# A fused deformable bottleneck and grouped bottleneck on eight cores: two layouts in the first 1x1, a flipped second half, a last tile in halves

## The chip, the cores and the metric

One Trainium2 chip; the same program runs on all 8 of its cores, on different data. The time is that of the slowest core, in microseconds (us) of the device. A core has a TensorE (PE, matmuls), a VectorE (DVE), a ScalarE (ACT), a GpSimd (POOL, here it only issues transfers) and a SyncE (SP, which issues most transfers); transfers run on 16 DMA engines.

## The reference

Two layers on x of 4 images, 1024 channels, 64x64 pixels, all float32:

```python
# layer 0
out = relu(frozen_bn(conv2d(x, w1), g1, b1, m1, v1))             # 1x1, 1024 -> 256
offset = conv2d(out, w_off, pad=1, bias=b_off)                   # 3x3, 256 -> 18
out = deform_conv3x3(out, offset, w2)                            # 4 corners per tap, 9 taps
out = relu(frozen_bn(out, g2, b2, m2, v2))
x1 = relu(frozen_bn(conv2d(out, w3), g3, b3, m3, v3) + x)        # 1x1, 256 -> 1024
# layer 1, 4 groups, an 8x8 mask spread over the image
out = relu(gconv1x1(x1 * m)) * m
out = relu(gconv3x3(out)) * m
y = relu(gconv1x1(out) + x1)
```

`frozen_bn` is `x * scale + shift` with `scale = g / sqrt(v + 1e-5)` and `shift = b - m * scale`, per channel.

## The kernel before

Each core makes one half (32 rows) of one image, but runs the first 1x1 over all 64 rows of it, because the deformable taps may reach anywhere. It works in two stages.

**Stage A, the table.** The image is cut into 8 tiles of 8 rows (512 pixels); `ORDER` says which tile is step n. A tile has 8 chunks k of 128 input channels. For every chunk ACT rounds the 512 pixels to the matmul type (`x_high_part`, tile `x_hi`), DVE makes the remainder (`x_low_part`, `x_lo`), and PE adds three products (hi·hi, lo weights·hi, hi·lo) for each of two output halves: 6 matmuls of 512 columns, channels on partitions. `x_hi` and `x_lo` are rings of 5 chunks. The weights are cut in the same manner, in rounds (`split_high`, `split_low`), at places that `SPLIT_AT` lists. When the tile is done, ACT applies scale, shift and ReLU out of PSUM (`mid_relu`), PE transposes 8 blocks so that pixels lie on partitions (`turn_mid`), ACT copies them (`pixels_copy`) and SP stores them four times over into `corner_table` in DRAM (`store_pixels`): a row of the table holds a pixel and the one below, so that one gather of two rows brings four corners. The tiles of the core's own half also stay on chip in `window`, channels on partitions, for the offset convolution (`offconv`, six blocks of rows), whose results become coordinates, weights and indices on DVE (`positions`, `batch_floors`, `batch_samples`).

**Stage B, the blocks.** Six blocks of 6, 6, 6, 6, 5 and 4 rows. POOL gathers the corners of each tap and 128 pixels with an indirect DMA, once every store into the table has landed. ACT and DVE weigh them (`weigh`, `interpolate`), PE transposes the sums (`turn_val`), and PE runs the taps (`tap`), `conv3` and the three grouped convolutions (`gconv1` to `gconv3`), a block behind. The 33rd row is a halo for the grouped 3x3. Outputs are stored by SP.

Each engine runs its own list in the order of the code; semaphores join the lists. So an instruction that waits holds up all that stands behind it on its engine, and SP's list of transfers is such a list too.

Second halves begin at row 31 of the image and wrap around, so both kinds of core have their rows in rising order; both write 33 rows of output, of which one is dropped.

## Time and profile before

| | |
|---|---|
| median of 3 timed runs | 493.59 us (479.4 to 506.16) |
| time of the profiled execution | 462.75 us |
| span of its slowest core (core 4), first to last instruction | 460.8 us |
| spans of its cores | 455.3 to 460.8 us |
| PE busy / DVE / ACT / POOL, share of the span | 90% / 73% / 58% / 34% |
| mean of DMA over the span | 259 GB/s |

The profiled execution is 30.84 us quicker than the median of the timed runs. Durations are read from it; around its span lie 1.95 us. Matmuls are pipelined and the end of each is modelled, so the pace of PE is read from the starts.

### The profile page before, as it was taken

The numbers are of one execution on the slowest core, as the hardware profiler recorded it, in microseconds if no ns is written. First come the engines' busy times: TensorE is split into PE (matmuls) and PEld (weight loads), VectorE is DVE, ScalarE is ACT, GpSimd is POOL, SyncE is SP. The second block draws the span as 40 slices with busy tenths as digits, with TensorE's granted clock in tenths as the row PEclk, the third lists the DMA queues.
The fourth block names the chain that finished last, engine by engine and source line by source line (L and its number), as shares of the span: only waits on it lengthen the run. The fifth ranks groups of instructions, "written<-read, shape, count | busy, mean of one in ns | idle before, by whom it ended". The sixth has DMA issues, their size and how long they took to land.

```text
span 460.8 us, 7816 instructions; the slowest of 8 cores (455.3 to 460.8 us)
## 1 busy us (share of the span) xinstructions
PE 417.0 (90%) x2745; PEld 324.9 (71%) x2745; DVE 337.5 (73%) x771; ACT 265.0 (58%) x585; POOL 158.4 (34%) x165
## 2 busy tenths in 40 slices
PE   2799999999848677699989999999999999999994
PEld 1577678787316566599778986798768876796652
DVE  2575474643148978689799999899988888899454
ACT  2464455454316545668566675877676665665443
POOL 1000000000055566457555555464544444330000
PEclk9999999999988979899999999999999999999999
DMA  7999979997579979998999999999998899972205
GB/s 206 313 332 299 303 220 289 278 236 204 128 214 317 300 233 297 296 315 281 304 289 321 279 307 293 329 309 290 274 300 267 215 265 299 319 236 88 77 24 204
DMA packets 48979, 119.26 MB, mean 259 GB/s; under 512 B 5259, under 2 KB 19979, under 8 KB 48940
## 3 DMA queue, kind: packets, MB, share of 16 engines
q0 software_dynamic: 22400, 81.27, 58.0%
q1 hardware_dynamic: 26108, 36.44, 26.1%
q10 hardware_dynamic: 432, 1.05, 0.7%
q8 instruction: 21, 0.34, 0.3%
q14 instruction: 18, 0.15, 0.2%
HBM read 101.44 MB, written 17.31 MB: 258 GB/s over the span
## 4 chain that ended last, share of the span: by engine, by line
PE 69%; DVE 10%; SPq 9%; issue 5%; ACT 4%; DMA 3%; ACTq 0%; DVEq 0%
PE psV L552 11%; PE psD L572 8%; PE psR L636 8%; PE psD L573 7%; PE psD L574 7%; DVE val L1033 4%; PE psA L595 4%; PE psA L596 3%; PE psA L600 3%; SPq L350 3%; PE psR L619 3%; DMA corner_table<-pixels 3%; SPq L368 2%; PE psA L672 2%; PE psD L520 2%
## 5 line engine op out<-in xcount | busy, mean ns | idle before, releaser
L452 POOL DMA_INDIRECT corners<-corner_table,samples x153 | 153.3, 1002 | 188.8 <-DVE val L1033 94.7
L1033 DVE SCALAR_TENSOR_TENSOR val<-corners,samples,val 128x256 f32<-128x256 f32 (+1 forms) x360 | 150.7, 478 | 17.4 <-issue 13.7
L787 ACT ACTIVATE val<-corners,samples 128x256 f32<-128x256 f32 (+1 forms) x252 | 110.9, 499 | 48.1 <-DMA corners<-corner_table,samples 35.5
L572 PE MATMUL psD<-valT_hi,w_hi 128*128 128x384 f32 (+2 forms) x216 | 79.8, 369 | 15.9 <-DVE valT_lo L1040 15.9
L552 PE MATMUL psV<-const_sb,val 128*128 128x128 f32 (+1 forms) x504 | 77.4, 278 | 7.2 <-DVE val L1033 7.1
L800 ACT ACTIVATE valT_hi<-psV 128x384 fp32r<-128x384 f32 (+2 forms) x108 | 49.5, 458 | 56.7 <-PE psV L552 47.6
L552 PEld LDWEIGHTS psV<-const_sb,val 128*128 128x128 f32 (+1 forms) x504 | 62.8, 144 | 15.0 <-issue 10.3
L896 DVE TENSOR_TENSOR x_lo<-y,x_hi 128x512 fp32r<-128x512 f32 x64 | 41.6, 687 | 41.9 <-ACT x_hi L727 41.7
L574 PE MATMUL psD<-valT_lo,w_hi 128*128 128x384 f32 (+2 forms) x216 | 71.2, 330 | 0.0
L573 PE MATMUL psD<-valT_hi,w_lo 128*128 128x384 f32 (+2 forms) x216 | 71.2, 330 | 0.0
L1040 DVE TENSOR_TENSOR valT_lo<-psV,valT_hi 128x384 fp32r<-128x384 f32 (+2 forms) x108 | 54.4, 519 | 16.3 <-ACT valT_hi L800 12.7
L572 PEld LDWEIGHTS psD<-valT_hi,w_hi 128*128 128x128 f32 x216 | 41.4, 192 | 33.8 <-DVE valT_lo L1040 22.8
L727 ACT ACTIVATE x_hi<-y 128x512 fp32r<-128x512 f32 x64 | 35.6, 628 | 13.3 <-DMA y<-in_x 13.3
L573 PEld LDWEIGHTS psD<-valT_hi,w_lo 128*128 128x128 f32 x216 | 41.7, 193 | 0.0
L574 PEld LDWEIGHTS psD<-valT_lo,w_hi 128*128 128x128 f32 x216 | 41.5, 192 | 0.0
L520 PE MATMUL psA<-x_hi,w_hi 128*128 128x512 f32 x64 | 26.7, 417 | 11.6 <-DVE x_lo L896 11.3
L636 PE MATMUL psR<-ga,gw_sb 64*64 64x320 f32 (+1 forms) x432 | 35.7, 463 | 0.4 <-DVE ga L1094 0.4
L595 PE MATMUL psA<-def_hi,w_hi 128*128 128x384 f32 (+2 forms) x96 | 33.2, 350 | 0.0
L596 PE MATMUL psA<-def_hi,w_lo 128*128 128x384 f32 (+2 forms) x96 | 30.5, 323 | 0.0
L825 ACT ACTIVATE y<-y,bn_shift 128x384 f32<-128x384 f32 (+2 forms) x48 | 26.4, 582 | 6.1 <-DVE y L1062 6.1
L1062 DVE SCALAR_TENSOR_TENSOR y<-psA,bn_scale,y 128x384 f32<-128x384 f32 (+2 forms) x48 | 26.8, 576 | 3.8 <-PE psA L600 3.6
L520 PE MATMUL psD<-x_hi,w_hi 128*128 128x512 f32 x64 | 26.3, 411 | 0.7 <-DVE x_lo L896 0.3
(110 smaller groups left out, 510.8 us busy)
## 6 DMA issues: line engine op xcount, KB each, us to landing
y<-in_x SPq DMA_DIRECT2D x15, 1024.0 KB, 15.2
corner_table<-pixels SPq DMA_DIRECT2D x32, 256.0 KB, 6.6
out<-y SPq DMA_DIRECT2D x12, 384.0 KB
out<-y SPq DMA_DIRECT2D x12, 320.0 KB
raw<-in_w POOLq DMA_DIRECT2D x6, 512.0 KB, 8.5
corners<-corner_table,samples POOLq DMA_INDIRECT x153
y<-in_x SPq DMA_DIRECT2D x3, 256.0 KB, 7.5
gw_sb<-in_gw SPq DMA_DIRECT2D x1, 576.0 KB, 10.1
```

The source lines that it names most:

```text
L452: nc.gpsimd.indirect_dma_start(corners[0:parts, n % GS, :], None, cells, bass.IndirectOffsetOnAxis(ap=index.bitcast(U32), axis=0),).then_i ...
L520: pe.matmul(banks[m][:], w1_hi[:, k, chunk], hi, start=k == 0, stop=False)
L552: mm = pe.matmul(psV[m][:, t * P:t * P + parts], val[0:parts, g % 2, sum_of(t, corner), m * P:(m + 1) * P], ident[0:parts, 0:parts], is_tr ...
L572: pe.matmul(psD[o][:, 0:px], w2_hi[:, m, k, chunk], hi, start=k == 0 and m == 0, stop=False)
L573: pe.matmul(psD[o][:, 0:px], w2_lo[:, m, k, chunk], hi, start=False, stop=False)
L574: mm = pe.matmul(psD[o][:, 0:px], w2_hi[:, m, k, chunk], lo, start=False, stop=last)
L595: pe.matmul(ps, w3_hi[:, k, chunk], hi[:, k, 0:px], start=k == 0, stop=False)
L636: mm = pe.matmul(rows_of(psR[half][to:to + 64, 0:rows * IMG]), gw2_sb[part, slot, j, :], ga[part, e % 2, slot, above + ky:above + ky + row ...
L787: nc.scalar.activation(val[0:parts, g % 2, sum_of(t, corner), :], corners[0:parts, n % GS, corner * CMID:(corner + 1) * CMID], ACT.Copy, s ...
L800: nc.scalar.activation(valT_hi[:, m, 0:px], psV[m][:, 0:px], ACT.Copy).then_inc(valT_ready, 1)
L1033: v.scalar_tensor_tensor(total, corners[0:parts, slot, corner * CMID:(corner + 1) * CMID], sample(h, corner, t, k)[0:parts], total, ALU.mu ...
L1040: v.tensor_tensor(valT_lo[:, m, 0:px], psV[m][:, 0:px], valT_hi[:, m, 0:px].bitcast(F32), ALU.subtract).then_inc(valT_rest, 1)
```

## The change

All cores now have the half that they own at the top of their local image: for a second half the host turns the rows upside down, turns the kernels of the 3x3 convolutions with them, and a constant of +1 or -1 (`direction`) turns the sign of the vertical offsets (`turn_woff`, one step in `batch_norms`). The wrap in the indices goes away, and only 32 rows are written. The last block writes 4 rows where it wrote 5.

The tiles of the other half (far tiles: steps 0, 2, 4 and 7) are made with pixels on partitions: `x_hi` and `x_lo` are the stationary operands and the weights stream, 12 matmuls of 256 columns a chunk. They need no transpose. Scale and shift now differ along the free dimension, so they are loaded as rows that are broadcast over the partitions (2 transfers of 256 KB), put together on DVE (`row_variance`, `row_norms`), and applied by DVE (`scale_pixels`: two products out of PSUM and a sum for each half of a tile), and ACT only does the ReLU (`pixels_relu`).

The last tile is far and is done in two halves of 256 pixels, whose input goes to buffers of its own (`end_half`, one of them the buffer of the raw weights). The very last stores are two on SP and two on ACT. `offconv(0)` and its coordinates move from step 2 and 3 to steps 5 and 6. `x_lo` has a ring of 4.

```diff
-ORDER = [7, 0, 1, 6, 5, 4, 2, 3]
+ORDER = [4, 0, 5, 1, 6, 2, 3, 7]
...
+            load_x(1, 2)
+            sp.dma_start(rows_in[:], bn_row[0:2].partition_broadcast(P)).then_inc(rows_loaded, 16)
+            sp.dma_start(rows_more, bn_row[2:4].partition_broadcast(P)).then_inc(rows_loaded, 16)
+            load_x(2, 2)
...
+            sp.wait_ge(x_low, chunk_no(END, KC // 2, 0))
+            sp.sem_inc(sp_waits, 1)
+            sp.dma_start(end_half[0][:, 0:KC // 2], x[END, :, KC // 2:KC, HALF_PX:PIX]).then_inc(end_in, 16)
+            store_pixels(6)
+            store_pixels(END, range(0, 2))
+            store_pixels(END, range(2, TILES), [0])
...
+            def far_chunk(n, k, half):
+
+                c = chunk_no(n, k, half)
+                tiles = range(2 * half, 2 * half + 2) if n == END else range(TILES)
+                for t in tiles:
+                    at = (t - tiles[0]) * P
+                    hi, lo = x_hi[:, c % XR, at:at + P], x_lo[:, c % XL, at:at + P]
+                    to = far_bank(n, t)
+                    pe.matmul(to, hi, w1_hi[:, k, :], start=k == 0, stop=False)
+                    pe.matmul(to, hi, w1_lo[:, k, :], start=False, stop=False)
+                    mm = pe.matmul(to, lo, w1_hi[:, k, :], start=False, stop=k == KC - 1)
+                mm.then_inc(chunk_done, 1)
...
+                        if n == 2 and k == 0:
+                            pixels_relu(0, 0)
+                            pixels_relu(0, 1)
+                        if n > 1 and half == 0 and k == 4 and not OWN_TILES[n - 1]:
+                            pixels_relu(n - 1, 0)
+                            pixels_relu(n - 1, 1)
...
+            act.wait_ge(pixels_ready, 2 * N_A)
+            for dy in range(2):
+                to, px = stored_rows(ROWS * ORDER[END] + 4, END % 2, range(2, TILES), 1, dy)
+                act.dma_start(to, px).then_inc(table_stored[END % 2], 16)
...
+            def scale_pixels(n, half):
+
+                dve.wait_ge(chunk_done, chunk_no(n, KC, half if n == END else 0))
+                if FAR_BEFORE[n]:
+                    dve.wait_ge(pixels_ready, 2 * max(i for i in range(n) if not OWN_TILES[i]) + half + 1)
+                for t in (2 * half, 2 * half + 1):
+                    v.tensor_tensor(scaled[:, half, (t % 2) * CMID:(t % 2 + 1) * CMID], far_bank(n, t), row_gamma, ALU.mult
+                                    ).then_inc(scaled_free, 1)
+                dve.wait_ge(scaled_free, TILES * FAR_BEFORE[n] + 2 * half + 2)
+                both = scaled[:, half, :].rearrange("p (t c) -> p t c", t=2)
+                v.tensor_tensor(both, both, row_beta.unsqueeze(1).to_broadcast([P, 2, CMID]), ALU.add
+                                ).then_inc(scaled_sum, 1)
...
+            def row_norms():
+
+                dve.wait_ge(rows_root, 1)
+                row_link(v.reciprocal(row_var, row_var))
+                row_link(v.tensor_tensor(row_gamma, row_gamma, row_var, ALU.mult))
+                row_link(v.tensor_tensor(row_mean, row_gamma, row_mean, ALU.mult))
+                row_link(v.tensor_tensor(row_beta, row_beta, row_mean, ALU.subtract))
...
+                        if (n, k) == (1, 1):
+                            row_variance()
+                        if (n, k) == (1, 4):
+                            batch_norms()
+                        if (n, k) == (1, 5):
+                            row_norms()
```

How it stands in the engines' lists, at three places. On DVE, in the second tile (step 1), before:

```order
L985 RECIPROCAL scratch<-scratch 128x12 [waits bn_root]
L986 TENSOR_TENSOR bn_scale<-scratch,bn_sb 128x12 [waits bn_steps]
L987 TENSOR_TENSOR scratch<-bn_scale,bn_sb 128x12 [waits bn_steps]
L988 TENSOR_TENSOR bn_shift<-bn_sb,scratch 128x12 [waits bn_steps]
L990 TENSOR_TENSOR const_sb<-const_sb,boff_sb 128x72 [waits bn_steps]
L896 TENSOR_TENSOR x_lo<-y,x_hi 128x512 [waits x_high,bn_steps]
```

and now, in the same tile, from its sixth chunk to the work on the first tile's result (`scaled`):

```order
L1061 RECIPROCAL scratch<-scratch 128x256 [waits rows_root]
L1062 TENSOR_TENSOR rows_in<-rows_in,scratch 128x256 [waits rows_steps]
L1063 TENSOR_TENSOR scratch<-rows_in,scratch 128x256 [waits rows_steps]
L1064 TENSOR_TENSOR rows_in<-rows_in,scratch 128x256 [waits rows_steps]
L1014 TENSOR_TENSOR x_lo<-y,x_hi 128x512 [waits chunk_done,x_high,rows_steps]
L1014 TENSOR_TENSOR x_lo<-y,x_hi 128x512 [waits chunk_done,x_high]
L1023 TENSOR_TENSOR scaled<-psA,rows_in 128x256 [waits chunk_done]
```

The row scales and the work on a finished far tile now stand between the remainders that PE waits for.

On ACT, where the third tile (step 2) begins, before:

```order
L746 ACTIVATE pixels<-psV 128x512 [waits turned] x2
L727 ACTIVATE x_hi<-y 128x512 [waits chunk_done,x_in1_1] x2
L727 ACTIVATE x_hi<-y 128x512 [waits chunk_done,x_in2_0] x2
L737 ACTIVATE window<-psD,bn_shift,bn_scale 128x512 [waits chunk_done] x2
L727 ACTIVATE x_hi<-y 128x512 [waits chunk_done,x_in2_0] x2
```

and now:

```order
L823 ACTIVATE x_hi<-y 128x512 [waits chunk_done,x_in1_1] x4
L849 ACTIVATE pixels<-scaled 128x512 [waits scaled_sum] x2
L823 ACTIVATE x_hi<-y 128x512 [waits chunk_done,x_in2_0] x2
L828 ACTIVATE window<-psD,bn_shift,bn_scale 128x512 [waits bn_steps,chunk_done] x2
L823 ACTIVATE x_hi<-y 128x512 [waits chunk_done,x_in2_0] x2
```

The first tile's pixels moved from the middle of step 1 to ahead of the first chunk of step 2.

On SP, the last transfers of stage A, before:

```order
L404 DMA y<-in_x 128x8x64
L368 DMA corner_table<-pixels 64x4x256 [waits pixels_ready]
L368 DMA corner_table<-pixels 64x4x256 x3
L368 DMA corner_table<-pixels 64x4x256 [waits pixels_ready]
L368 DMA corner_table<-pixels 64x4x256 x3
```

and now:

```order
L448 DMA raw<-in_x 128x4x256 [waits weights_split]
L448 DMA raw<-in_x 128x4x256
L449 DMA y<-in_x 128x8x64
L406 DMA corner_table<-pixels 64x4x256 [waits pixels_ready]
L406 DMA corner_table<-pixels 64x4x256 x3
L453 DMA raw<-in_x 128x4x256 [waits x_low]
L406 DMA corner_table<-pixels 64x4x256 [waits pixels_ready]
L406 DMA corner_table<-pixels 64x4x256 x3
L406 DMA corner_table<-pixels 64x2x256 [waits pixels_ready]
L406 DMA corner_table<-pixels 64x2x256 x3
```

A part of the last tile's input (L453) is loaded only when chunks 0 to 3 of its first half have been used up.

## Rows read from the trace of the kernel before

**Rows 1.** Windows: stretch, its length, busy time per engine, granted clock, DMA share, GB/s.

```profile
136.00:142.00 6.00, 3.47 (x22) 2.36 (x26) 4.13 (x12) 3.29 (x9) 2.62 (x3) 0.53 0.98 302
...
200.00:300.00 100.00, 98.08 (x687) 81.50 (x686) 89.33 (x206) 70.18 (x161) 56.46 (x56) 1.00 0.97 302
```

**Rows 2.** ACT in order of time at tile ends: start, length, line, [idle before, releaser].

```profile
103.32 1.45 ACT L737 ACTIVATE window<-psA,bn_shift,bn_scale 128x512 f32<-128x512 f32 x2 [2.73 <-PE psA L522]
...
115.45 1.45 ACT L737 ACTIVATE window<-psD,bn_shift,bn_scale 128x512 f32<-128x512 f32 x2 [3.77 <-PE psD L522]
117.65 1.08 ACT L746 ACTIVATE pixels<-psV 128x512 f32<-128x512 f32 x2 [0.75 <-PE psV L471]
```

**Rows 3.** PE at the third tile's first matmul and the fourth after it, 512 columns.

```profile
37.05 0.39 PE L520 MATMUL psA<-x_hi,w_hi 128*128 128x512 f32 x1
...
37.96 0.39 PE L521 MATMUL psA<-x_hi,w_lo 128*128 128x512 f32 x1
```

**Rows 4.** PE in order of time in the last block's taps, 256 columns.

```profile
430.12 0.28 PE L572 MATMUL psD<-valT_hi,w_hi 128*128 128x256 f32 x1
430.24 0.28 PE L573 MATMUL psD<-valT_hi,w_lo 128*128 128x256 f32 x1
```

**Rows 5.** Weight loads of PE at the same place.

```profile
430.12 0.19 PEld L573 LDWEIGHTS psD<-valT_hi,w_lo 128*128 128x128 f32 x1
430.24 0.19 PEld L574 LDWEIGHTS psD<-valT_lo,w_hi 128*128 128x128 f32 x1
```

**Rows 6.** The chain of waits: one tile's transposes, and an input transfer's issue.

```profile
6.95 0.59 SPq L350
...
72.27 0.87 PE psV L471 x8
```

**Rows 7.** DVE by line and shape up to 140 us: count, busy us, mean ns, idle before.

```profile
L891 DVE TENSOR_TENSOR w_lo<-raw,w_hi 128x1024 fp32r<-128x1024 f32 x7 | 8.5, 1220 | 0.0
L885 DVE CAST w_hi<-raw 128x1024 fp32r<-128x1024 f32 x7 | 4.8, 687 | 0.0
...
L891 DVE TENSOR_TENSOR w_lo<-raw,w_hi 128x256 fp32r<-128x256 f32 x1 | 0.4, 426 | 0.0
...
L985 DVE RECIPROCAL scratch<-scratch 128x12 f32<-128x12 f32 x1 | 0.2, 220 | 0.0
...
L986 DVE TENSOR_TENSOR bn_scale<-scratch,bn_sb 128x12 f32<-128x12 f32 x1 | 0.2, 171 | 0.0
```

**Rows 8.** DVE in order of time in the second tile.

```profile
24.17 0.22 DVE L985 RECIPROCAL scratch<-scratch 128x12 f32<-128x12 f32 x1
...
25.04 0.23 DVE L990 TENSOR_TENSOR const_sb<-const_sb,boff_sb 128x72 f32<-128x72 f32 x1
...
32.98 2.50 DVE L896 TENSOR_TENSOR x_lo<-y,x_hi 128x512 fp32r<-128x512 f32 x4 [1.45 <-ACT x_hi L727]
```

**Rows 9.** DMA issue at 6.95 us (second half of tile 1): KB, us to landing.

```profile
y<-in_x SPq DMA_DIRECT2D x1, 1024.0 KB, 20.0
```

**Rows 10.** ACT at the first chunk of the second tile.

```profile
22.90 1.15 ACT L727 ACTIVATE x_hi<-y 128x512 fp32r<-128x512 f32 x2 [2.59 <-DMA y<-in_x]
```

**Rows 11.** SP's stores of the last three tiles: ns min/median/max, first and last start.

```profile
L368 SPq DMA_DIRECT2D corner_table<-pixels x12: 575/826/3204, 98.6 to 121.0; - x12
...
DMA to landing us min/median/max: 3.1/4.6/8.8
```

**Rows 12.** POOL and PE in order of time where stage B begins.

```profile
126.52 1.03 POOL L452 DMA_INDIRECT corners<-corner_table,samples  x1 [55.60 <-DVE scratch L948]
...
138.53 2.64 PE L552 MATMUL psV<-const_sb,val 128*128 128x128 f32 x10 [6.42 <-DVE val L1033]
```

**Rows 13.** The chain of waits at the very end.

```profile
446.06 2.92 PE psR L636 x40
...
449.72 2.36 PE psR L636 x32
...
454.09 3.25 ACT y L831 x8
```

More of the change, by code:

```diff
@@ L74 @@
 XR = 5
+XL = 4
 GS = 7
@@ L1018, in _ @@
+            scale_pixels(END, 1)
             positions(1)
@@ L1196 @@
     gw1 = np.ascontiguousarray(T(L1["w1"].reshape(4, 64, 2, P), 3, 0, 2, 1).reshape(P, KC, 64)[:, CHUNKS])
-    gw2 = T(L1["w2"].reshape(2, 2, 64, 64, TAPS), 0, 3, 1, 4, 2).reshape(P, 2, TAPS, 64)
+    gw2 = [T(taps(upright(L1["w2"], half)).reshape(2, 2, 64, 64, TAPS), 0, 3, 1, 4, 2).reshape(P, 2, TAPS, 64)
+           for half in range(2)]
     w = T(L1["w3"].reshape(2, 2, 256, 64), 0, 3, 1, 2)
```

429 lines of the change are left out of this document (259 added, 170 removed).

## The prediction

> **What bounds the kernel now.** I read the page first, for the shares of busy time in the table above; they are means over two stages, so the windows come next. In stage B PE is busy 98.08 of 100 us while the DMA share is 0.97 [rows 1]: both are full, and nothing in the change touches the work there but for the very end. Stage B therefore moves as a whole with the time at which its first gather can start, 126.52 us, and PE's first transpose of gathered values comes 12.0 us after that, at 138.53, after an idle 6.42 us [rows 12]. So the question is when the last store of the table lands.
>
> In stage A the tile ends are read from ACT, which waits for the last chunk of each: 103.32 and 115.45 us [rows 2], 12.13 us a tile. PE alone explains that. Matmuls of 512 columns start 0.227 us apart (four in 0.91 us [rows 3]), and 48 of them make 10.9 us. The tile's eight transposes are 0.87 us on the chain [rows 6], and I put the remainder up to 12.13 with them: 1.24 us for a tile's turn. Stage A is bound by PE from the third tile (first matmul at 37.05 us [rows 3]) to the last matmul at 115.4 us, and every wait that PE gets there delays stage B by as much.
>
> **The change, part by part.** The sum is for the first gather, then for the end.
>
> *1. The row scales, +6.4 us at the start of the third tile.* DVE's list gets a wait for the scale rows behind the second tile's second chunk. The transfer ahead of them in SP's list is the second half of tile 1, issued at 6.95 [rows 6] and landed 20.0 later [rows 9], at 26.95 us; the first half landed when ACT went on at 22.90 [rows 10]. So a 1 MB transfer takes 4.05 us here, and 0.5 MB more would take 2.0 at that pace and little if it runs beside the others; I take 1.5, so the rows are there at 28.4 us (27.3 to 29.5). From there DVE works in a line, since each remainder that PE waits for stands behind something new. One `x_low_part` takes 0.60 us in a row of four (2.50 us with the last one's 0.69 [rows 8]); there are six until the end of the tile, 3.6. The weights' cut is 0.60 and 1.14 us when it runs into the next instruction (0.69 and 1.22 alone [rows 7]). `row_variance` is taken as 0.35. `batch_norms` was 1.10 us from 24.17 to 25.27 [rows 8] and gets a sixth step: 1.3. `row_norms` has three products of 128x256 at 0.43 [rows 7] and a reciprocal over 256 elements. No row shows that. The reciprocal of 12 elements took 220 ns where a product of 12 took 171 [rows 7], 4 ns more per element, so that 256 of them lie between 0.43 (no extra) and 1.45 us; I take the upper end, because the row that is nearest shows the extra, and with 0.2 for the waits between the four it makes 2.95. `scale_pixels` is four products out of PSUM at 0.43, two sums of 128x512 at 0.69 [rows 8], and gaps: 3.2. Together 13.1 us. ACT's list then has `pixels_relu` ahead of the third tile's first chunk: 0.55 for the second half of it (two such copies in 1.08 [rows 2]), 0.57 for `x_high_part` [rows 10] and 0.70 for its remainder. The third tile's first matmul thus comes at 28.4 + 15.0 = 43.4 instead of 37.05. Bounds: +4.2 with a cheap reciprocal and rows at 27.3, +7.5 with rows at 29.5.
>
> On the reciprocal the Trainium skill ("VectorE: DVE Perf Modes") says that the divide repeats 8 times; at 0.96 GHz ("Trainium Kernel Development and Optimization", NeuronCore Architecture) 256 elements would be 2.1 us, an estimate, and the term would be +7.1. The row of 12 elements, 49 ns above a product, is about half of that.
>
> *2. Far chunks, +1.9 us.* 12 matmuls of 256 columns, each with its own weight load. In the last block's taps such matmuls start 0.12 us apart [rows 4], with a load for each at the same pace [rows 5]. So a chunk is 1.44 us against 1.36. For the 24 chunks of steps 2, 4 and 7 that is +1.9; steps 0 and 1 lie inside term 1.
>
> *3. Turns, -2.25 us.* From step 2 on there are four turns instead of six, at 1.24 each: -2.5. The new turn of the edge is two transposes of 0.11 [rows 6]: +0.25. `offconv(0)` costs the same at its new place.
>
> *4. The last tile in halves, +2.8 us.* A half chunk is 0.72 us on PE, while what interrupts ACT keeps its size. At the third half chunk `mid_relu` takes 1.45 [rows 2] and the rounding and the remainder of 256 columns some 0.8 after it, against 1.44 of PE's work in stock: +0.8. The second half's first chunk waits for both of its loads, and the later one is issued only after the fourth half chunk is used up, some 3 us into the tile. 512 KB must land within the 4.8 us or so that the first half lasts on; at 4.05 us per MB, 2.0 for half of one, on top of the 3.1 to 4.6 us that a store of 256 KB takes to land [rows 11], I expect 5.5 to 6, and ACT and DVE need another 0.8: +2.0, with 0 to 4 as bounds.
>
> The last matmul so moves by 6.4 + 1.9 - 2.25 + 2.8 = +8.85 us, to 124.3.
>
> *5. From the last matmul to the first gather, -3.1 us.* Now: `mid_relu`, turn, copy, four stores on SP, of which the last is issued at 121.0 [rows 11], and 5.5 us later the first gather starts [rows 12]; 11.1 us in all. Then: `scale_pixels` of a half (0.43 + 0.43 + 0.69 and a wait, 1.6), the ReLU 0.55, and two stores on each of two queues, the last one issued at about 3.0 us and half as large; with 5.0 us behind it, 8.0. Bounds 6.3 to 9.5.
>
> The Trainium skill ("DMA: Bandwidth & Descriptors", Issuing engines are not separate DMA queues) holds that all issuers share the same 16 DMA engines and only issue time is saved. By it the second queue is worth two issues, 1.15 to 1.65 us at the 575 to 826 ns [rows 11], and no faster landing; the 5.0 above would not shrink further.
>
> PE is not late for that: `offconv(1)` to `offconv(4)` take it some 14 us behind the last matmul as before, and first values come 8.0 + 12.0 us behind it.
>
> *6. The end, -1.9 us.* The last block's 72 matmuls of `gconv2` take 2.92 + 2.36 us [rows 13]; they run in pairs, 0.147 us for 320 columns, and with 256 at the 0.12 of [rows 4] 36 pairs save 0.95. Eight ReLUs in 3.25 [rows 13] lose about a seventh, 0.45. The masked copy, the last `gconv3`, one sum, the zeroing of a row that goes away, and the last transfer give another 0.5.
>
> Sum: 8.85 - 3.1 - 1.9 = **+3.85 us**, on 462.75 us 466.6, or 0.8%. With every bound at its low end it is -2.2, at its high end +8.6.
>
> The transfers that feed steps 3 to 6, weighed against the lists of SP, all issue 8 us or more ahead of their use; I cost them at nothing. If that cover is gone, the price is the wait of PE one for one.
>
> **Rivals.**
>
> *The scales cost nothing.* If the rows land beside tile 1 and PE never runs dry in the second tile, the third begins when PE is through with 16 chunks: 37.05, less a turn of 1.24, plus eight far chunks at 0.08, 36.4 us. For it: PE's stock of three chunks covers 4 us. Against it: 13 us of DVE work with six remainders in it, while PE needs only 11. It gives 3.85 - 6.4 - 0.6 = -3.2 us, 459.6.
>
> *The clock falls in the new waits (slower).* Where PE had been idle for 6.42 us, the six us that follow have a granted clock of 0.53 [rows 1, 12], so nearly all at the lower of the two levels, 1.2 GHz. The waits of term 1 are pieces of 0.5 to 2.8 us, that of term 4 some 2 us. If each of the two longest is enough to bring that stretch on, each costs 6 times 0.47, 2.8 us: +9.5 us, 472.2, slower by 2.05%. It decides from a wait somewhere between nothing and 6.4 us; these rows do not say where.
>
> *Weight loads come out into the open (slower).* In far chunks the stationary side is the fresh activation, not a weight that lies there. If its load (0.11 us by the transposes, 0.87 for eight [rows 6]) did not hide behind the matmul before, a matmul would take 0.23 instead of 0.12, a chunk 2.75, and 32 chunks +42 us: 508. Against it stand [rows 4, 5], where activations stream and loads hide; a transposed block, with an activation as the stationary side, also takes 0.11 in all. The Trainium skill ("TensorE: Matmul & The Clock Gate", Part 3, What overlaps and what doesn't) has it that loads overlap running matmuls only when their row groups differ, which they don't here; by that rule this rival holds, and the rows say otherwise.
>
> *More than 2% faster.* Even the first rival with an even half boundary and a hand-over of 6.3 us gives -7.8, so this needs something that I don't see.
>
> **How the numbers follow.** Forecast 0.60, scales for nothing 0.20, clock 0.14, loads 0.02, something faster 0.04. A change of 2% is about what a measurement of this kernel can tell from no change, as its timed runs spread by more. Faster by over 2%: 0.05. Slower by over 2%: the two rivals, less the half of the clock's that stays just within, and the top of the forecast: 0.15. Within: 0.80. These are of like with like.
>
> The time itself depends on the execution that it is set against. Four of before are shown, 462.75, 479.4, 493.59 and 506.16; their median is 486.5, which is 1.4% under the median of the timed three. With +3.85 it makes 490. The range has to hold a time from any of these levels: from 462.75 - 4.8, a little under the first rival, to 506.16 + 2, **458 to 508**. The forecast's own range at one level is -2.2 to +8.6 us.
>
> **What would show it.** PE's first matmul of step 2 at 43.4 us with about 2.8 us of idle time before it that ACT's `x_hi` ends; far matmuls 0.12 us apart; a wait of some 2 us for the `raw` transfer in the middle of the last tile; last matmul at 124.3; first gather 8 us after it; the last part from the end of the last block's taps shorter by 1.9. I am wrong if the third tile starts before 41 or after 45, if stage B no longer moves with the first gather, or if a far chunk takes more than 1.5 us.

## The result, and the profile after

| | before | after |
|---|---|---|
| median of the runs, us | 486.5 (four runs, 461.82 to 506.16) | 476.48 (four runs, 471.07 to 525.27) |
| profiled execution, us | 462.75 | 473.43 |
| mean span of the eight cores in it, us | 457.8 | 464.3 |
| ratio of like runs | | 1.0161, 95% interval 1.0084 to 1.0239 |

The kernel became slower by 1.6%; 0.8% was forecast, which is just under the interval. The medians run the other way because some runs of either kernel have a pair of cores that is tens of us late; the ratio, here and below, leaves those runs out. The two profiled executions alone are 2.3% apart. The time is that of the slowest core, so the first view of the changed kernel is the span of every core:

```profile
core 0: 462.2 us, clock 0.980
core 1: 458.8 us, clock 0.975
core 2: 463.4 us, clock 0.981
core 3: 458.9 us, clock 0.988
core 4: 463.1 us, clock 0.982
core 5: 471.6 us, clock 0.972
core 6: 465.6 us, clock 0.975
core 7: 470.9 us, clock 0.972
```

Before, all eight lay between 455.3 and 460.8 us. Cores 0 to 3 lost 3.95 us on their mean, as much as the forecast has; cores 5 and 7 lost over 13. So there are two questions: whether the terms hold on the quiet cores, and what happens to the others. A table by stage, made from PE's and POOL's rows of both traces (mean of eight cores, us), gives the places:

| stretch | forecast | before | after | moved by |
|---|---|---|---|---|
| start to third tile's first matmul | +6.4 | 35.9 | 46.6 | +10.7 |
| from there to the last matmul of stage A | +2.45 | 78.0 | 80.2 | +2.2 |
| last matmul to first gather | -3.1 | 11.5 | 7.15 | -4.35 |
| first to last gather, cores 0 to 3 | 0 | 282.8 | 279.8 | -3.0 |
| first to last gather, cores 4 to 7 | 0 | 284.4 | 287.5 | +3.1 |
| last gather to the end | -1.9 | 48.8 | 46.7 | -2.1 |

The forecast was read on core 4, whose third tile began later than the mean before; on that core it moved from 37.05 to 45.77, by 8.7.

**The second tile.** DVE in order of time on core 5 (start, length, line, what it does, in brackets the idle time before and who ended it):

```profile
31.62 0.29 DVE L1056 TENSOR_SCALAR scratch<-scratch 128x256 f32<-128x256 f32 x1 [6.90 <-DMA scratch<-in_bn_row]
...
37.52 1.74 DVE L1061 RECIPROCAL scratch<-scratch 128x256 f32<-128x256 f32 x1
...
45.96 1.29 DVE L1014 TENSOR_TENSOR x_lo<-y,x_hi 128x512 fp32r<-128x512 f32 x2 [1.21 <-ACT x_hi L823]
```

PE on the same core, its waits up to the third tile:

```profile
32.70 0.79 PE L583 MATMUL psD<-x_hi,w_hi 128*128 128x512 f32 x1 [5.49 <-DVE x_lo L1014]
...
41.42 0.50 PE L583 MATMUL psD<-x_hi,w_hi 128*128 128x512 f32 x1 [1.42 <-DVE x_lo L1014]
...
46.80 0.36 PE L596 MATMUL psA<-w_hi,x_hi 128*128 128x256 f32 x1 [2.36 <-DVE x_lo L1014]
```

The chain is the one that was forecast, row by row: from the rows' landing to the third tile 15.2 us on every core (15.0 forecast). The landing is late: 31.62 instead of 28.4, and 29.9 to 33.4 over the cores. These rows answer to [rows 3, 8].

**The clock.** Windows of the changed kernel (columns as in [rows 1]): core 5 in the second tile, then cores 0 and 1 where the third begins, at 48.45 and 45.10 us:

```profile
26.00:40.00 14.00, 8.51 (x30) 6.23 (x28) 8.07 (x16) 3.13 (x6) 0.53 (x1) 0.76 1.00 322
...
48.00:52.00 4.00, 3.55 (x18) 3.58 (x19) 3.53 (x6) 3.54 (x7) 0.00 (x0) 0.57 1.00 319
...
45.00:49.00 4.00, 3.90 (x32) 3.93 (x33) 3.52 (x5) 3.80 (x7) 0.00 (x0) 1.00 1.00 279
```

From 26 to 40 us, the second tile with its waits, the granted clock is 0.76 on five cores and 0.88 on cores 3, 4 and 7. In the third, core 0 is mostly at the lower level, 1.2 GHz, behind a wait of 2.37 us, and core 1 is not, behind one of 2.38. The third tile takes 14.9 to 15.0 us on cores 0, 2, 4 and 6 and 13.5 on the four others: the clock's rival came true at 1.5 us on half of the cores.

**Far chunks** (core 5, matmuls and weight loads, as [rows 4, 5]):

```profile
48.07 0.28 PE L597 MATMUL psR<-w_lo,x_hi 128*128 128x256 f32 x1
48.19 0.28 PE L598 MATMUL psR<-w_hi,x_lo 128*128 128x256 f32 x1
```

```profile
48.07 0.19 PEld L598 LDWEIGHTS psR<-w_hi,x_lo 128*128 128x128 f32 x1
48.19 0.19 PEld L596 LDWEIGHTS psA<-w_hi,x_hi 128*128 128x128 f32 x1
```

0.12 us each, with a load of a fresh activation behind every matmul: the loads stay hidden. The Trainium skill ("TensorE: Matmul & The Clock Gate", Part 3, What overlaps and what doesn't) has it that they hide only between different row groups; this trace, where all take 128 rows and start 0.12 us apart, says otherwise.

**The hand-over.** ACT at the end of stage A on core 5, and POOL's first gather (as [rows 2, 12]):

```profile
118.81 0.42 ACT L823 ACTIVATE x_hi<-end_x 128x256 fp32r<-128x256 f32 x1 [0.50 <-DMA raw<-in_x]
...
127.91 0.63 ACT L849 ACTIVATE pixels<-scaled 128x512 f32<-128x512 f32 x1 [4.28 <-DVE scaled L1027]
128.57 1.45 ACTq L891 DMA_DIRECT2D corner_table<-pixels  x2
```

```profile
133.27 1.00 POOL L504 DMA_INDIRECT corners<-corner_table,samples  x1 [56.05 <-DMA corner_table<-pixels]
```

In the middle of the last tile ACT waits 0.50 us for the second half's load, and PE not at all (0.6 us at most, on core 4). The last matmul is at 126.08, so the first gather starts 7.2 us behind it.

**The first gathers on a late core.** In the kernel before, the fourth offset convolution was half done when the first gather started. PE and POOL on core 5:

```profile
124.07 3.39 PE L493 MATMUL psR<-window,woff_sb 128*32 128x384 f32 x36
125.64 1.00 POOL L452 DMA_INDIRECT corners<-corner_table,samples  x1 [55.67 <-DVE scratch L948]
```

Now the two start together. All engines on core 5, some of the rows (`remote`: the profile shows the waiting engine's release, but not who made it):

```profile
133.28 3.39 PE L553 MATMUL psR<-window,woff_sb 128*32 128x384 f32 x36
...
136.60 0.55 PE L564 MATMUL psR<-const_sb,offs 128*128 128x128 f32 x3
...
139.05 1.18 PE L553 MATMUL psA<-window,woff_sb 128*32 128x315 f32 x5 [0.18 <-issue]
...
140.55 1.17 PE L553 MATMUL psA<-window,woff_sb 128*32 128x315 f32 x4 [0.32 <-issue]
...
142.78 1.50 PE L553 MATMUL psA<-window,woff_sb 128*32 128x315 f32 x8 [1.06 <-issue]
...
143.58 0.49 ACT L856 ACTIVATE offs<-psR 128x384 f32<-128x384 f32 x1 [9.64 <-remote]
143.59 0.38 DVE L1093 TENSOR_REDUCE batch_scratch<-psR 128x54 f32<-128x216 f32 x1 [6.38 <-remote]
...
147.04 1.21 POOL L504 DMA_INDIRECT corners<-corner_table,samples  x1 [5.49 <-DVE val L1204]
```

The same on core 1:

```profile
134.90 0.55 PE L564 MATMUL psR<-const_sb,offs 128*128 128x128 f32 x3
...
135.54 0.49 ACT L856 ACTIVATE offs<-psR 128x384 f32<-128x384 f32 x1 [3.31 <-PE psR L564]
135.55 0.38 DVE L1093 TENSOR_REDUCE batch_scratch<-psR 128x54 f32<-128x216 f32 x1
...
141.16 1.21 POOL L504 DMA_INDIRECT corners<-corner_table,samples  x1 [1.16 <-DVE val L1204]
```

DVE's read of the turned offsets (L1093) needs PE's three transposes. On core 1 it follows them by 0.65 us; on core 5 by 6.99, and in those 7 us PE issues the next offset convolution in pieces, with gaps for which the profile shows no cause. DVE's list stands still, the corners are not summed, and the eighth gather starts 13.8 us behind the first (9.5 on core 1). A second such stop of 4 us follows at 152 us, and core 5 needs 291.6 us from first to last gather. I call this a late update of PE.

From 200 to 300 us [rows 1] has 98.08 us of PE and 0.97 of the DMA engines; core 5 is still a little lower after the late start:

```profile
200.00:300.00 100.00, 94.86 (x635) 80.66 (x633) 87.11 (x201) 68.61 (x158) 53.03 (x56) 0.98 0.94 296
```

**The end**, the three pieces of the chain that answer to [rows 13]:

```profile
458.82 2.39 PE psR L727 x40
461.95 1.93 PE psR L727 x32
...
465.65 2.73 ACT y L947 x8
```

They are 0.53, 0.43 and 0.52 us shorter; I had 0.95 for the first two and 0.45 for the third.

### The profile page after: what moved, and what is told of

Read it like the earlier page. It is cut to its first block, busy times and chain, and to the rows that moved or that the text cites. A ratio compares the mean times of both kernels' runs of the same rounds, so it can differ in the third digit from the quotient of the medians.

```text
span 471.6 us, 8263 instructions; the slowest of 8 cores (458.8 to 471.6 us)
## 1 busy us (share of the span) xinstructions
PE 421.3 (89%) x2907; PEld 337.9 (72%) x2907; DVE 350.3 (74%) x805; ACT 261.4 (55%) x586; POOL 154.8 (33%) x165
## 3 DMA queue, kind: packets, MB, share of 16 engines
q1 hardware_dynamic: 27230, 36.44, 25.5%
## 4 chain that ended last, share of the span: by engine, by line
PE 63%; DVE 15%; DMA 8%; issue 5%; ACT 3%; SPq 2%; another core or an unknown queue 2%; POOL 1%; ACTq 0%; DVEq 0%; POOLq 0%
PE psV L642 9%; PE psD L663 7%; PE psR L727 7%; PE psD L664 6%; PE psD L665 6%; DVE val L1204 6%; DMA scratch<-in_bn_row 4%; PE psA L686 4%; PE psA L691 3%; PE psA L687 3%; PE psR L710 3%; PE psA L763 2%; DVE valT_lo L1211 2%; DMA corners<-corner_table,samples 2%
## 5 line engine op out<-in xcount | busy, mean ns | idle before, releaser
L504 POOL DMA_INDIRECT corners<-corner_table,samples x153 | 149.7, 978 | 198.9 <-DVE val L1204 107.2
L663 PE MATMUL psD<-valT_hi,w_hi 128*128 128x384 f32 (+2 forms) x216 | 80.2, 372 | 13.9 <-DVE valT_lo L1211 13.0
L1211 DVE TENSOR_TENSOR valT_lo<-psV,valT_hi 128x384 fp32r<-128x384 f32 (+2 forms) x108 | 54.3, 518 | 21.0 <-ACT valT_hi L916 13.9
L1014 DVE TENSOR_TENSOR x_lo<-y,x_hi 128x512 fp32r<-128x512 f32 x56 | 36.7, 687 | 27.4 <-ACT x_hi L823 23.3
L823 ACT ACTIVATE x_hi<-y 128x512 fp32r<-128x512 f32 x56 | 31.5, 624 | 17.5 <-DMA y<-in_x 14.5
L727 PE MATMUL psR<-ga,gw_sb 64*64 64x384 f32 (+2 forms) x432 | 34.7, 454 | 0.5 <-DVE ga L1263 0.4
L596 PE MATMUL psA<-w_hi,x_hi 128*128 128x256 f32 x64 | 19.8, 310 | 11.1 <-DVE x_lo L1014 11.0
L583 PE MATMUL psD<-x_hi,w_hi 128*128 128x512 f32 x48 | 20.2, 421 | 8.9 <-DVE x_lo L1014 8.9
```

What stands on the lines that cost most here:

```text
L504: nc.gpsimd.indirect_dma_start(corners[0:parts, n % GS, :], None, cells, bass.IndirectOffsetOnAxis(ap=index.bitcast(U32), axis=0),).then_i ...
L663: pe.matmul(psD[o][:, 0:px], w2_hi[:, m, k, chunk], hi, start=k == 0 and m == 0, stop=False)
L727: mm = pe.matmul(rows_of(psR[half][to:to + 64, 0:rows * IMG]), gw2_sb[part, slot, j, :], ga[part, e % 2, slot, above + ky:above + ky + row ...
L1211: v.tensor_tensor(valT_lo[:, m, 0:px], psV[m][:, 0:px], valT_hi[:, m, 0:px].bitcast(F32), ALU.subtract).then_inc(valT_rest, 1)
```

## The experiments

All of them start from the changed kernel. My theory of the loss was two things: the scale rows cost the third tile more than forecast, and late updates of PE lengthen stage B on some cores. The rivals stand in each expectation. Where no ratio to the kernel before is given, none is on record. What the profiled executions gave (us; means of eight cores, medians for "to first gather"; in the last two columns the longest value and the range over the cores, without six cores that need over 297 us from first to last gather):

| kernel | second tile | third tile | last matmul | to first gather | first gather to first value, longest | first to last gather |
|---|---|---|---|---|---|---|
| before | 23.4 | 35.9 | 113.9 | 11.5 | 12.0 | 282.1 to 285.6 |
| after | 25.0 | 46.6 | 126.8 | 7.1 | 13.7 | 279.3 to 291.9 |
| after, again | 25.0 | 47.3 | 127.8 | 7.1 | 13.5 | 279.8 to 287.9 |
| norms last | 25.9 | 42.8 | 124.6 | 7.2 | 13.5 | 281.8 to 288.9 |
| early rows | 28.2 | 44.5 | 125.1 | 7.1 | 13.7 | 281.1 to 293.2 |
| rows by PE | 24.1 | 37.0 | 120.9 | 7.2 | 13.7 | 280.8 to 292.9 |
| ReLU later | 24.3 | 37.2 | 118.5 | 7.1 | 13.6 | 281.1 to 292.9 |
| ReLU last | 24.2 | 37.1 | 118.6 | 7.1 | 13.9 | 283.4 to 294.9 |
| one queue | 24.5 | 46.5 | 128.6 | 9.1 to 9.7 | 13.7 | 280.6 to 292.4 |
| swapped | 25.8 | 47.4 | 129.6 | 7.2 | 13.5 | 279.7 to 288.6 |
| held | 25.3 | 46.8 | 128.7 | 14.9 | 11.5 | 281.4 to 288.0 |
| held less | 25.1 | 46.5 | 127.0 | 11.7 | 11.3 | 280.6 to 285.4 |
| rows by PE, held | 24.7 | 37.9 | 119.5 | 11.7 | 10.8 | 278.6 to 288.8 |
| few offsets | 25.5 | 47.4 | 127.9 | 7.1 | 11.0 | 280.0 to 296.0 |

### The scale rows

**Norms last.**

```diff
-                        if (n, k) == (1, 1):
+                        if (n, k) == (1, 6):
                             row_variance()
...
-                        if (n, k) == (1, 5):
-                            row_norms()
+                            if (n, k) == (1, 7):
+                                row_norms()
                             if n and k == (7 if n == 1 else 2) and not OWN_TILES[n - 1]:
                                 scale_pixels(n - 1, 0)
```

> The changed kernel with one thing moved: in the second tile DVE asks for the scale rows behind the seventh chunk instead of the second, the root of the rows stands behind ACT's seventh chunk, and the products of the scales stand behind the eighth chunk, right ahead of scale_pixels. Theory (DVE's list stands still for the rows, and PE starves behind it): the wait of 6.9 us on DVE shrinks to 2 us or less, and the second tile's remainders run through. From rows landed at 31.6 us: 0.3 for the variance, 0.6 for the root, 1.3 for the last chunk, 3.2 for the scales, 2.8 for the scaling, 0.6 for the ReLU, 1.3 for the third tile's first chunk give its first matmul at about 41.7 instead of 46.8 us; the first gather comes 5 us earlier, and cores 0 to 3 end 5 us earlier, at a median of about 455.6. Rival (it is the length of the chain from the landing on, wherever the wait stands): third tile at 45 us or later, first gather within 2 us of the changed kernel's. Rival (the clock that fell behind the wait costs as much as the wait): a gain of 7 us or more.

DVE on core 4 no longer waits for the rows:

```profile
31.00 0.28 DVE L1057 TENSOR_SCALAR scratch<-scratch 128x256 f32<-128x256 f32 x1
...
32.95 1.75 DVE L1062 RECIPROCAL scratch<-scratch 128x256 f32<-128x256 f32 x1
```

PE there waits once, at the third tile:

```profile
41.03 0.55 PE L596 MATMUL psA<-w_hi,x_hi 128*128 128x256 f32 x1 [5.92 <-DVE x_lo L1015]
```

The third tile comes at 42.8 on the mean (41.7 expected): at 41.0 to 41.2 on cores 1, 2, 4 and 7, but still at 45.1 to 45.4 on cores 0, 5 and 6, whose second tile began late, as the first rival had it. The last matmul is 5 us earlier than in the swapped kernel on the same chip. So standing in line for the rows cost 3.8 of the 10.7 us on the mean, 5.5 on the early cores; the chain itself is the larger part. The four runs took 493.84 to 520.86 us.

**Early rows.**

```diff
+            sp.dma_start(rows_in[:], bn_row[0:2].partition_broadcast(P)).then_inc(rows_loaded, 16)
+            sp.dma_start(rows_more, bn_row[2:4].partition_broadcast(P)).then_inc(rows_loaded, 16)
             load_x(1, 2)
-            sp.dma_start(rows_in[:], bn_row[0:2].partition_broadcast(P)).then_inc(rows_loaded, 16)
-            sp.dma_start(rows_more, bn_row[2:4].partition_broadcast(P)).then_inc(rows_loaded, 16)
```

> The changed kernel with the loads of the scale rows issued ahead of the second tile's instead of behind them; nothing else moves. Theory (the landing of the rows sets the third tile's start): the rows are there by 22 us, DVE's wait of 6.9 us for them is gone; the second tile starts 1.5 to 2 us later (0.5 MB ahead of it), and with 15 us of DVE work from there, half of which runs while x lands, the third tile comes at 40 to 41 us instead of 46.6; first gather 5.5 us earlier. Rival (what is won on the rows is lost on the second tile, as both share the same transfers): third tile at 44 us or later.

The rival won: the second tile starts 3.2 us later, the third only 2.1 earlier, and the ratio to the kernel before is 1.0249 (1.0105 to 1.0393). It prices the load: 0.5 MB of broadcast rows cost the tile behind it 3.2 us. In the changed kernel the rows landed at 31.62 against 28.4: I had 1.5 for this price, so it explains 1.7 us of that; the second tile's later start, 1.6 us, is the rest.

**Rows by PE.** No row is loaded. The columns of `bn_scale` and `bn_shift`, which are there anyway, are spread by a matmul.

```diff
+            def row_norms():
+
+                for i, column in enumerate((bn_scale, bn_shift)):
+                    for m in range(MC):
+                        v.tensor_scalar(rows_more[:, i, m * P:(m + 1) * P], ident, column[:, m:m + 1], None, ALU.mult
+                                        ).then_inc(rows_steps, 1)
...
+                        if n == 1 and k == 2:
+                            pe.wait_ge(rows_steps, 5)
+                            pe.matmul(psV[0][:], ones, rows_more.rearrange("p i c -> p (i c)"), start=True, stop=True
+                                      ).then_inc(rows_root, 1)
...
+                        if n == 1 and k == 5:
+                            act.wait_ge(rows_root, 1)
+                            nc.scalar.activation(rows_in[:].rearrange("p i c -> p (i c)"), psV[0][:], ACT.Copy
+                                                 ).then_inc(rows_loaded, 1)
```

> The changed kernel with its scale rows made on the chip instead of loaded: DVE multiplies the identity by the two columns of bn_scale and of bn_shift (four products of 128x128), one matmul of ones by these spreads them over the partitions, ACT copies the 512 columns; no row is loaded, no root or reciprocal of 256 elements is left, and scale_pixels of the first tile stands behind the sixth and seventh chunk of the second. Theory (term 1, the scale rows, is all of what the third tile loses): PE has no wait over 1.5 us between the second tile's first matmul and the third's, which comes at 36 to 37.5 us on the mean of the cores (35.9 in the kernel before, 46.6 in the changed one); the last matmul at 116 to 118, the first gather at 123 to 125, and on the cores without late updates spans of 450 to 454 us, 1 to 1.5% below the kernel before. Rival (the third tile waits for tile 1's transfers and the weights' cut as well): third tile at 40 us or later, spans at 455 or more.

PE on core 1, the spreading matmul (1.02 us) and the third tile's first:

```profile
27.29 1.02 PE L613 MATMUL psV<-scratch,scaled 128*128 128x512 f32 x2
...
35.73 0.28 PE L595 MATMUL psA<-w_hi,x_hi 128*128 128x256 f32 x1
```

The third tile is at 37.0, as expected: the scale rows, with their load, their work on DVE and the place of the scaling, were all but 1.1 us of that term. But the last matmul came only at 120.9, 3 us or more too late, and the profiled execution took 469.76 us, with a mean of 460.0 over the cores where the kernel before has 460.3 on that chip (450 to 454 expected on cores without late updates). ACT on core 3 has the reason, which I had not foreseen:

```profile
59.90 1.15 ACT L852 ACTIVATE pixels<-scaled 128x512 f32<-128x512 f32 x2 [9.88 <-DMA corner_table<-pixels]
```

The ReLU that refills `pixels` waits for the first tile's stores, which lie in SP's list behind the loads of the fourth and fifth tile. In the changed kernel everything ran ten us later and the stores had landed.

**ReLU later, ReLU last.** Two kernels that move that ReLU away:

```diff
-                        if n > 1 and half == 0 and k == 4 and not OWN_TILES[n - 1]:
+                        if n > 1 and half == 0 and k == (7 if n == 3 else 4) and not OWN_TILES[n - 1]:
```

> The kernel with its rows made by PE, and pixels_relu of the third tile moved in ACT's list from behind the fourth chunk of the fourth tile to behind its seventh. In the kernel with rows by PE, ACT stood up to 9.9 us there for the stores of the first tile, which lie behind 4 MB of loads, and PE ran dry for 1.1 to 6.1 us. Theory (that wait took back what the rows had given): the fourth tile takes 12.4 us on the mean of the cores instead of 16.6, the last matmul comes at 116 to 117.5 instead of 120.9, the first gather 7.2 later; cores without late updates of PE end at a mean of 455 to 457 us where the kernel before has 460, and the whole is 0 to 1% faster than before, as the slowest core may still be one with late updates. Rival (the stores are late for the next use too): a wait of 3 us or more for them behind the seventh chunk, last matmul at 119 or later.

```diff
+                        if (n, k) == (4, 1):
+                            pixels_relu(2, 0)
+                            pixels_relu(2, 1)
-                        if n > 1 and half == 0 and k == (7 if n == 3 else 4) and not OWN_TILES[n - 1]:
+                        if n > 3 and half == 0 and k == 4 and not OWN_TILES[n - 1]:
```

> The kernel with rows by PE, with pixels_relu of the third tile moved on to behind the first chunk of the fifth tile. Behind the seventh chunk of the fourth tile ACT still waited 3.3 us for the stores. Theory (that is the last thing the stores hold up): no wait of ACT for a store over 1 us, the fourth tile at 12.4 to 13.5 us, the last matmul at 117 to 118 on the mean of the cores, cores 0 to 3 at a mean of 454.5 to 456.5 us, 0.8 to 1.2% under the kernel before on the same chip, and the kernel within 1% of it either way by its slowest core. Rival (PE's pause of 2 us in the fourth tile is DVE's, by the weights' cut and the scaling): last matmul as before the move, 118.5.

With the first, ACT still waits behind the seventh chunk (core 1):

```profile
57.52 1.15 ACT L852 ACTIVATE pixels<-scaled 128x512 f32<-128x512 f32 x2 [3.24 <-DMA corner_table<-pixels]
```

With the second it does not (core 0), and PE pauses all the same, for DVE:

```profile
59.62 1.15 ACT L852 ACTIVATE pixels<-scaled 128x512 f32<-128x512 f32 x2
```

```profile
57.17 0.50 PE L582 MATMUL psD<-x_hi,w_hi 128*128 128x512 f32 x1 [1.66 <-DVE x_lo L1022]
```

The first move gained 2.4 us of the last matmul's time (1.0 to 2.5 less than expected), the second nothing: there the rival was right, and the remaining pause, 1.1 to 2.9 us over the cores, is the weights' cut and the scaling in DVE's list. ReLU last is the best kernel: its ratio to the kernel before is 1.0004 (0.995 to 1.0057), the mean of its cores 458.2 us against 460.1 on the same chip, its slowest core 464.0 against 463.7. That rests on the three quickest of its thirteen runs; its profiled execution, with core 5 at 470.0, took 471.89 us and is not among them. ReLU later had 1.0151 (1.0062 to 1.0239; 0 to 1% faster expected) on another chip with nearly the same stage A; the two differ by their slowest cores alone.

### The hand-over

**One queue.**

```diff
-            store_pixels(END, range(2, TILES), [0])
+            store_pixels(END, range(2, TILES))
...
-            act.wait_ge(pixels_ready, 2 * N_A)
-            for dy in range(2):
-                to, px = stored_rows(ROWS * ORDER[END] + 4, END % 2, range(2, TILES), 1, dy)
-                act.dma_start(to, px).then_inc(table_stored[END % 2], 16)
```

> The changed kernel with the last two stores of the table back on SP's queue behind the other two. By my term 5 (issue time is what the second queue saves) the last store is issued 1.2 to 1.6 us later, and the first gather comes 8.1 to 8.5 us behind the last matmul instead of 6.9; every core ends 1.2 to 1.6 us later. Rival (all stores share the same 16 engines and the landing sets the time): the first gather moves by less than 0.4 us.

9.1 to 9.7 us on cores 2 to 7 instead of 7.1, so the second queue is worth 2.0 to 2.6 us, more than expected; the rival is out. Cores 0 and 1, whose last matmul came at 133 us, had 7.8. In the rows of cores 2 to 5 the last store is issued 4.5 us behind the last matmul instead of 3.2, and the gather starts 4.7 to 5.2 us behind that instead of 3.9. The Trainium skill ("DMA: Bandwidth & Descriptors", Issuing engines are not separate DMA queues) holds that only issue time is saved; that is 1.3 us of it, and on these cores the other 0.8 to 1.3 was landing.

### Late updates

**Held, and held less.** The first gather waits for the fifth or the fourth offset convolution.

```diff
+            pool.wait_ge(offconv_done, 5)
             pool.sem_inc(pool_waits, 1)
             n = 0
```

> The changed kernel with its first gather held until PE is through with the fifth offset convolution. Theory (on cores 4 to 7 the semaphore updates of PE come late by 2.5 to 6.6 us when gathers run beside the offset convolutions, and that is what cores 5 and 7 lose): first gather 6 to 7 us later on all cores, but no update of PE late by more than 1.5 us there, first to last gather on cores 5 and 7 down from 291.7 to about 278 us, and their spans at 464 to 466 us, no longer above cores 0 to 3, which come to 464 to 469. Rival (the delay belongs to the start of the gathers on these cores whatever PE does): the delays stay, first to last gather on cores 5 and 7 stays over 287 us, and their spans rise to 475 or more.

> The changed kernel with its first gather held until PE is through with the fourth offset convolution (the held kernel waited for the fifth). Theory (a gather beside the offset convolutions makes PE's updates late): the first gather comes 10.5 to 11 us behind the last matmul, as far as in the kernel before; late updates of PE remain, but one of up to 5 us per core instead of two, and first to last gather stays under 286 us on every core of an undisturbed pair. Rival (any offset convolution beside the gathers costs the same): some core has its first value 13.4 us or more behind its first gather, and 287 us or more from first to last gather.

Held less (4 in the place of 5), core 5: DVE reads the turned offsets ahead of the first gather, which starts at 140.80, and the eighth gather is 11.6 us behind the first:

```profile
140.31 0.38 DVE L1094 TENSOR_REDUCE batch_scratch<-psR 128x54 f32<-128x216 f32 x1
```

```profile
152.38 0.94 POOL L505 DMA_INDIRECT corners<-corner_table,samples  x1 [3.31 <-DVE val L1205]
```

Neither kernel has a core with a first value later than 11.5 us. Held, the first gather came 7.8 us later rather than 6 to 7, a core reached 288 us from first to last gather, and the whole is 1.028 (1.0193 to 1.0367) of the kernel before, so its spans missed the expectation (465.9 to 482.8 us where 464 to 469 was expected); held less stays under 286 on every core, as expected, but its first gather comes 4.5 us later: its one run took 475.13 us, as long as the changed kernel beside it (475.75).

**Swapped.** The halves of an image change cores.

```diff
-        image, half = divmod(core, 2)
+        image, half = core // 2, 1 - core % 2
```

> The changed kernel with the two halves of each image given to each other's core: the second, upside-down half runs on cores 0, 2, 4 and 6. Theory (it is what the second half does, its mirrored order or its data): the long spans move to cores 4 and 6 (469 to 472 us), and cores 5 and 7 come to 462 to 466. Rival (it is the place on the chip, whatever runs there): cores 5 and 7 stay at 468 to 472, 5 us or more above cores 4 and 6.

Neither answer: cores 5 and 7 have 283.9 and 282.6 us from first to last gather, core 3 has 288.0 with a first value at 13.5, core 4 288.6 without one. So the loss is not the work of the second half, and not fixed to cores 5 and 7. The ratio is 1.0116 (1.0031 to 1.0201).

**After, again**

> The changed kernel as it is, beside the others: on cores without late updates a mean span 3 to 5 us above the kernel before, on the slowest core of an undisturbed run 7 to 10 us; first gather 7.1 us behind the last matmul. If the long spans belong to a die whose records are incomplete and not to cores 5 and 7, they may show on other cores here.

In its run of 475.75 us the mean of the cores is 465.9 us against 460.3 of the kernel before on that chip (5.6 more where 3 to 5 was expected), its slowest 473.9 against 464.6. Core 5 again has a first value at 13.5.

**Few offsets.**

```diff
                 for n, (m, j, group) in enumerate(OFF_MM):
+                    if b >= 3 and n >= 4 and n not in last.values():
+                        continue
```

> The changed kernel with 28 of the 36 matmuls left out of each offset convolution from the fourth on, so that PE has 8 short ones there instead of 36 (the offsets of blocks 3 to 5 are partial sums; the number and size of the gathers stay). Theory (PE's dense offset convolutions beside the first gathers make its updates late): the first gather still comes 7.1 us behind the last matmul, but no update of PE is late by more than 1.5 us; first value under 12 us behind the first gather on every core of an undisturbed pair (13.5 on cores 5 and 7 of the changed kernel), first to last gather under 286 us everywhere, and the slowest core of an undisturbed run at 462 to 467 us, no more than 5 us above the mean of the cores. Rival (it is the start of the gathers on these cores, whatever PE does): first values at 13.4 us and 287 us or more from first to last gather on one or two cores.

Half of the theory holds: the longest first value is 11.0 us. But cores 0, 6 and 7 still need 288 to 296 us from first to last gather, and the slowest core is at 478.8 us where 462 to 467 was expected; on core 7 the excess over core 5 comes behind the eightieth gather (4.5 us there, 14.6 at the end). As the offsets differ here, other addresses are read, so this says little on the rest.

**Rows by PE, held.** ReLU later with the hold of held less.

```diff
+            pool.wait_ge(offconv_done, 4)
             pool.sem_inc(pool_waits, 1)
             n = 0
```

> The same with its first gather held until PE is through with the fourth offset convolution. First gather 11.7 us behind the last matmul instead of 7.2, so 4.5 us more on cores without late updates; no first value 13 us or more behind the first gather, and no stretch from first to last gather over 286 us. Theory (the slowest core is made by late updates): slowest core of an undisturbed run 460 to 464 us, 0 to 4 us less than without the hold, and the spread over the cores falls from 12 us or so to 6 to 8. Rival (the spread comes from stage A, from when x lands): the same spread, and 4 us slower than without the hold.

No late first value, but 288.8 us on core 5, and the slowest core at 467.9 (mean of the two quickest runs; 460 to 464 expected) against 469.4 without the hold (of the three quickest): 1.5 us, no more than it scatters. The spread over the cores stays at 12 us in the profiled execution, as the rival had it. Holding is no cure.

**What these runs have in common.** In the fourteen profiles 15 cores have a first value 12.7 us or more behind the first gather; they need 290.6 us on average from first to last gather, the other 91 need 283.8. But eight of the 91 need 288.0 to 296.0 us too, so a late first value is not the only way to a long stage B. All 15 lie on the die (cores 0 to 3 in three profiles, 4 to 7 in the others) whose records are incomplete: in the changed kernel's profile cores 0 to 3 have some 6430 semaphore updates each, cores 4 to 7 4957 to 5087. No core of the kernel before, of a held kernel or of few offsets is among them. In all 15 the first gather starts between 0.9 us before and 0.1 us after PE begins the fourth offset convolution; in the kernel before it starts 1.5 to 1.6 us after that, and where it does so 0.7 us or more after (on cores 2 and 3 of one queue, on that die, 1.9 to 2.0) no first value is late. So a late first value was seen only where the first gather meets the start of a full offset convolution, and on that die; most but not all cores there have one, and what links the two is not shown. Whether it would come without the recording could not be tried, and which resource PE waits for stays open.

## Why the prediction was wrong, point by point

- **The size of the whole** is off: 0.8% forecast, 1.6% measured. On the mean of the eight profiled cores the time moved by 6.5 us instead of 3.85, and term 1 alone is 4.3 us off. On cores 0 to 3 the sum came out, +3.95 against +3.85 us, but by luck: their last matmul came 13.4 us later where I had 8.85, and a hand-over and a stage B that were 1.3 and 3.0 us shorter than forecast made up for it.
- **Term 1, mis-sized.** The step "so the rows are there at 28.4 us (27.3 to 29.5)" failed: 31.62, above my upper bound, as 0.5 MB of broadcast rows cost 3.2 us (early rows) where I took 1.5. The second tile itself began 1.6 us later, which I had not counted. The 15.0 us from there held (15.2), with a reciprocal of 1.74 instead of 1.45; by the estimate of 2.1 from the Trainium skill ("VectorE: DVE Perf Modes", First, the fixed hardware budget) I would have been too high by about as much. That it is the rows, rows by PE shows; load, norms and the place of the scaling changed there together.
- **Terms 2 to 4 held in the sum (+2.2 for +2.45), not one by one.** Far matmuls at 0.12 were right. `mid_relu` cost the last tile 0.87 (0.8 forecast); the half boundary, for which I had 2.0, cost 0.6 us at most, as the load landed in 3.96 us on core 5 instead of 5.5 to 6: I had put 2.0 for its transfer on top of a store's whole time to landing, in which a transfer is counted already. Unforeseen were 1.13 us in the fourth tile, DVE's scaling, and, but for a rival, the clock in the third.
- **Term 5 was mis-sized the good way**: -4.35 for -3.1. The last store was issued at 3.2 (3.0 forecast), but landed and was seen in 3.9 instead of 5.0.
- **Term 6**: -2.1 for -1.9.
- **"Stage B therefore moves as a whole with the time at which its first gather can start"** is the other step that failed, and on the slowest cores the dearer one. On cores 0 to 3 it became 3.0 us shorter, within the 279.3 to 286.2 that this program shows in its two profiles on cores without a late first value; on cores 5 and 7 it became 8.5 us longer, with late updates of PE at its start: their first values come 3.1 us later behind the first gather than before. I had counted the shorter hand-over as a pure gain; it also brought the first gather from the middle of the fourth offset convolution to its start. "PE is not late for that", with some 14 us for `offconv(1)` to `offconv(4)`, held on core 1, where PE turns the last of their results 13.8 us behind the last matmul, and failed on core 5, at 18.1. Held less, with no late first value and no core over 286 us, fits this tie; what makes up the 8.5 us beyond the first value stays open.
- **The rivals.** Scales for nothing: no. The clock: yes, at 1.5 us on half of the cores, less than the 2.8 I gave a wait. That price was a misreading: the window of [rows 1] begins at 136.00, 2.5 us before PE goes on at 138.53 [rows 12], so 3.5 of its six us were PE's to lose, 1.6 us at 0.47. Loads in the open: no. More than 2% faster: no. My slower rival was about stage A; the loss that decided lies in the spread over the cores, for which I had no rival. My bounds add up to -2.05 and +8.45 us, not to -2.2 and +8.6, which changes nothing here.

## What to carry to other kernels

A metric of the slowest core needs a forecast of the spread: a term that is right for the mean can still lose where one core's hand-over collides with something. Where per-channel columns are on the chip already, making rows of them with the identity and one matmul of ones (1.02 us) beat loading broadcast rows (the third tile began 9.6 us earlier); but look at what is late next, here the stores behind 4 MB of loads. A wait in an engine's list for a late transfer holds everything behind it: move the question behind the work that doesn't need the answer.

## What the runs showed of the hardware

- A broadcast load of 0.5 MB in two transfers, put ahead of the second tile's loads, moved that tile's start by 3.2 us (28.2 against 25.0).
- DVE's reciprocal of 128x256 took 1.74 us, four times a product (0.42).
- With two of four stores issued by ACT, the last landed and was seen in 3.9 us instead of 4.7 to 5.2 on six cores (one queue).
- Behind nearly equal waits (2.37 and 2.38 us) the granted clock was 0.57 from 48 to 52 us on core 0 and 1.00 from 45 to 49 us on core 1.
- On core 5, DVE's read came 7.0 us behind the transposes of PE that it needs, where core 1 took 0.65; meanwhile PE's issue broke into pieces. Such late first values lie on one die in every profile.
